# Two expert stages: products from high and low parts in float32r, and squares on ScalarE

## What was changed

Every product of the two expert stages is made from a high and a low part. The high part of a value is a copy of it in float32r, the low part is what the copy leaves, also in float32r, and a product is high x high + high x low + low x high, three float32r matmuls into the same PSUM bank. The parts of the input are made once per stage; the high part of a chunk's weights is made by ScalarE and the low part by GpSimd, two chunks ahead. VectorE reads the up product from PSUM and applies ReLU (layer 1: the bias) and the routing weight in one instruction. In layer 0 that weight is now the square root of the routing weight, ScalarE squares the result twice (once as the float32r high part, once in float32), and VectorE subtracts the two; GpSimd's square is gone. In layer 1 ScalarE writes the high part of the ReLU and VectorE the low part. The lag of the down product goes from 3 to 5 units, and the last turn of the loop is unrolled.

```diff
 (project_and_route, ScalarE)
-    e.copy(c["cT"][:, :], c["bank"][3][0:E, 0:GROUP]).then_inc(...)
+    e.activation(c["cT"][:, :], c["bank"][3][0:E, 0:GROUP], ACT.Sqrt if layer == 0 else ACT.Identity).then_inc(...)
 (experts)
-    TURNS, UT, LAG, RING, BUFS = (NCH + OFF) // CPT, CPT * GROUPS, 3, 4, 4
+    TURNS, UT, LAG, RING, BUFS, UPS = (NCH + OFF) // CPT, CPT * GROUPS, 5, 8, 4, 4
+    AHEAD, SPLIT_AT = 2, GROUPS - 1
...
-            if not (first and w < START + 4):
-                e.wait_ge(S["relu"], u - 3)
-            e.matmul(bank[UP + w % 4][:, 0:GROUP], wu[w // GROUPS % BUFS][:, :], xT[:, k, :], start=True, stop=True).then_inc(S["up_ps"], 1)
+                e.wait_ge(S["w_high"], f + 1)
+            if not (first and w < START + UPS):
+                e.wait_ge(S["weighted"], u - UPS + 1)
+            e.matmul(up_bank(w), wH[b][:, 0, :], xH[:, k, :], start=True, stop=False)
+            e.matmul(up_bank(w), wH[b][:, 0, :], xL[:, k, :], start=False, stop=False)
+            if k == 0:
+                e.wait_ge(S["w_low"], f + 1)
+            e.matmul(up_bank(w), wL[b][:, 0, :], xH[:, k, :], start=False, stop=True).then_inc(S["up_ps"], 1)
             if not (first and w < START + LAG):
                 down(e, u - LAG, (w - LAG) % UT)

         def down(e, u, w):
-            e.wait_ge(done, u + 1)
-            e.matmul(bank[ACC + w % GROUPS][:, 0:GROUP], wd[w // GROUPS % BUFS][:, :], h2[w % RING][:, :],
-                     start=False, stop=False, skip_group_check=True).then_inc(S["down_ps"], 1)
+            acc, b = bank[ACC + w % GROUPS][:, 0:GROUP], w // GROUPS % BUFS
+            e.wait_ge(S["high"], GROUPS + u + 1)
+            e.matmul(acc, wL[b][:, 1, :], hH[w % RING][:, :], start=False, stop=False, skip_group_check=True)
+            e.matmul(acc, wH[b][:, 1, :], hH[w % RING][:, :], start=False, stop=False, skip_group_check=True)
+            e.wait_ge(S["low"], GROUPS + u + 1)
+            e.matmul(acc, wH[b][:, 1, :], hL[w % RING][:, :], start=False, stop=False, skip_group_check=True).then_inc(S["down_ps"], 1)
+
+        def split_high(e, i, cc):
+            chunk_loaded(e, i, cc)
+            e.copy(wH[cc % BUFS][:, :, :], wu[cc % BUFS][:, :, :]).then_inc(S["w_high"], 1)
+
+        def split_low(e, i, cc):
+            b, f = cc % BUFS, i * CPT + cc - OFF
+            e.wait_ge(S["w_high"], f + 1)
+            e.tensor_tensor(wL[b][:, :, :], wu[b][:, :, :], wH[b][:, :, :].bitcast(F32), ALU.subtract).then_inc(S["w_low"], 1)
+
+        def later_chunk(split, e, i, w, last):
+            cc = w // GROUPS
+            if w % GROUPS == SPLIT_AT and not (last and cc >= CPT - AHEAD):
+                split(e, i + (cc + AHEAD) // CPT, (cc + AHEAD) % CPT)
+
+        def weigh(e, i, w, first):
...
+            e.wait_ge(S["up_ps"], u + 1)
...
+            if layer == 0:
+                e.scalar_tensor_tensor(out=ht[w % UPS][:, :], in0=up_bank(w), scalar=0.0, in1=weight_of(w),
+                                       op0=ALU.max, op1=ALU.mult).then_inc(S["weighted"], 1)
+            else:
...
+                e.scalar_tensor_tensor(out=ht[w % UPS][:, :], in0=up_bank(w), scalar=b1[cc % BUFS][:, :], in1=weight_of(w),
+                                       op0=ALU.add, op1=ALU.mult).then_inc(S["weighted"], 1)
+
+        def square_low(e, u, w, unknown):
+            e.wait_ge(S["squared"], u + 1)
...
+            e.tensor_tensor(hL[w % RING][:, :], h2[w % UPS][:, :], hH[w % RING][:, :].bitcast(F32), ALU.subtract).then_inc(S["low"], 1)
+
+        def relu_low(e, u, w, unknown):
+            e.wait_ge(S["high"], GROUPS + u + 1)
...
+            e.scalar_tensor_tensor(out=hL[w % RING][:, :], in0=ht[w % UPS][:, :], scalar=0.0, in1=hH[w % RING][:, :].bitcast(F32),
+                                   op0=ALU.max, op1=ALU.subtract).then_inc(S["low"], 1)
+
+        def vector_unit(e, i, w, first, last):
+            u = i * UT + w - START
+            weigh(e, i, w, first)
+            if not (first and w == START):
+                low_part(e, u - 1, (w - 1) % UT, not (first and w - 1 < START + RING))
+
+        def scalar_unit(e, i, w, first, last):
+            u = i * UT + w - START
+            later_chunk(split_high, e, i, w, last)
             e.wait_ge(S["weighted"], u + 1)
...
+            if layer == 0:
+                e.activation(hH[w % RING][:, :], ht[w % UPS][:, :], ACT.Square).then_inc(S["high"], 1)
...
+                e.activation(h2[w % UPS][:, :], ht[w % UPS][:, :], ACT.Square).then_inc(S["squared"], 1)
+            else:
+                e.activation(hH[w % RING][:, :], ht[w % UPS][:, :], ACT.Relu).then_inc(S["high"], 1)
+
+        def gpsimd_unit(e, i, w, first, last):
+            later_chunk(split_low, e, i, w, last)
...
 (the start of ScalarE's and of VectorE's program)
+                for k in range(GROUPS):
+                    e.copy(xH[:, k, :], xT[:, k, :]).then_inc(S["high"], 1)
+                    if k < AHEAD:
+                        split_high(e, 0, OFF + k)
...
+                for k in range(GROUPS):
+                    e.wait_ge(S["high"], k + 1)
+                    e.tensor_tensor(xL[:, k, :], xT[:, k, :], xH[:, k, :].bitcast(F32), ALU.subtract).then_inc(S["low"], 1)
```

## What the kernel has to compute

```python
def relu2(x):
    return jnp.square(jax.nn.relu(x))
# c: a token's routing weight for this expert, 0 for most of the 64
def body(acc, ew):
    wu, wd, c = ew
    return (acc + c[:, None] * (relu2(xf @ wu) @ wd), None)
routed, _ = jax.lax.scan(body, jnp.zeros_like(xf), (up_w, down_w, combine.T))
shared = relu2(xf @ shared_up_w) @ shared_down_w
return (routed + shared).reshape(B, S, Hd)
```

```python
mask = jax.nn.softmax(jnp.where(gate >= kth, gate, -jnp.inf), axis=-1)
h = jax.nn.relu(jnp.einsum('bsd,edh->bseh', x, W1) + b1)
y = jnp.einsum('bseh,ehd->bsed', h, W2) + b2
return (y * mask[..., None]).mean(axis=-2)
```

## Baseline

| what | value |
|---|---|
| median of 3 runs | 3390.79 us (3387.59 to 3393.08) |
| span of the profiled execution | 3373.9 us |
| TensorE products, busy | 2622.7 us (78%), 25,656 records |
| TensorE weight loads, busy | 1619.0 us (48%) |
| VectorE, busy | 2072.3 us (61%) |
| ScalarE, busy | 1426.5 us (42%) |
| GpSimd, busy | 1172.3 us (35%) |
| mean granted TensorE clock | 0.857 of full speed |

### Its profile

The page is one execution under the profiler, slowest core; times in us unless marked ns, Lnnn a source line. Parts: engine busy times, 40 slices in busy tenths (PEclk is TensorE's granted clock), DMA queues, the critical chain, the costliest instruction groups (busy, mean ns, idle before and its releaser), DMA issues. The chain is left out here.

```text
span 3373.9 us, 77071 instructions
## 1 busy us (share of the span) xinstructions
PE 2622.7 (78%) x25656; PEld 1619.0 (48%) x25656; DVE 2072.3 (61%) x4033; ACT 1426.5 (42%) x3034; POOL 1172.3 (35%) x1028
## 2 busy tenths in 40 slices
PE   1101799999999996299526761899999999995896
PEld 0100466666666664155214540566666666663453
DVE  7794577777777775644582221677777777775344
ACT  0100355555555553044212224455555555552342
POOL 3664333333333330099405431333333333320000
PEclk6555799999999997599866665899999999996898
DMA  0001555555565552277210013666555555551212
GB/s 20 22 27 41 114 115 111 113 115 110 116 118 113 112 103 62 63 178 175 70 53 14 16 39 94 119 116 116 112 118 113 113 112 113 113 98 51 84 55 62
DMA packets 238357, 304.48 MB, mean 90 GB/s; under 512 B 107103, under 2 KB 174735, under 8 KB 238271
## 3 DMA queue, kind: packets, MB, share of 16 engines
q1 hardware_dynamic: 238279, 303.50, 42.6%
HBM read 127.79 MB, written 28.17 MB: 46 GB/s over the span
## 5 line engine op out<-in xcount | busy, mean ns | idle before, releaser
L702 DVE TENSOR_REDUCE xa_mx<-bank 112x1 f32<-112x500 f32 x1536 | 1040.6, 678 | 488.1 <-PE bank L597 448.9
L649 ACT ACTIVATE xa_probs<-bank 125x448 f32<-125x448 f32 x1536 | 834.7, 543 | 787.9 <-PE bank L554 787.6
L554 PEld LDWEIGHTS bank<-xa_qstack,xa_kstack 98*125 98x125 bf16 x6144 | 597.4, 138 | 117.1 <-issue 4.6
L597 PE MATMUL bank<-xa_kstack,xa_qstack 98*112 98x500 bf16 x1536 | 645.3, 421 | 5.0 <-issue 4.7
L563 PE MATMUL bank<-xa_probs,xa_v 125*32 125x112 f32 x12288 | 614.9, 272 | 8.9 <-ACT xa_probs L649 7.6
L716 POOL TENSOR_TENSOR xa_krest<-xa_kf,xa_kparts 128x500 f32<-128x500 f32 x186 | 210.7, 1133 | 1142.3 <-DVE xa_kparts L691 1108.4
L554 PE MATMUL bank<-xa_qstack,xa_kstack 98*125 98x112 bf16 x6144 | 596.8, 220 | 0.0
L563 PEld LDWEIGHTS bank<-xa_probs,xa_v 125*32 125x32 f32 x12288 | 244.7, 108 | 279.3 <-ACT xa_probs L649 98.0
L1179 DVE TENSOR_TENSOR ex_weighted<-ex_relu,ex_cB 128x448 f32<-128x448 f32 x264 | 176.9, 671 | 250.6 <-ACT ex_relu L1171 227.2
L597 PEld LDWEIGHTS bank<-xa_kstack,xa_qstack 98*112 98x112 bf16 x1536 | 194.4, 127 | 263.0 <-issue 249.2
L538 PE MATMUL bank<-xa_ctx,xa_wk 128*128 128x500 f32 x384 | 217.8, 650 | 115.2 <-DMA xa_kstack<-in_key_rows 100.8
(11 more groups left out here) (222 smaller groups left out, 2829.1 us busy)
## 6 DMA issues: line engine op xcount, KB each, us to landing
xa_kstack<-xa_kparts SPq DMA_DIRECT2D x1024, 140.6 KB, 4.1
xa_ctx<-in_ctxT SPq DMA_DIRECT2D x64, 750.0 KB, 4.2
ex_cB<-expert_weights SPq DMA_DIRECT2D x68, 448.0 KB, 5.6
xa_qstack<-query_operands SPq DMA_DIRECT2D x64, 168.0 KB
ex_cB<-expert_weights SPq DMA_DIRECT2D x8, 896.0 KB, 4.3
query_operands<-sa_qx SPq DMA_DIRECT2D x64, 84.0 KB
query_operands<-pr_qx SPq DMA_DIRECT2D x64, 84.0 KB
ex_wu<-in_up SPq DMA_DIRECT2D x66, 64.0 KB, 1.8
```

The lines of the kernel that those rows point to most:

```text
L554: m = e.matmul(bank[SCORES + k][0:CH, c * Q:(c + 1) * Q], ks[b][:, j, lo:lo + CH], qs[b][:, j, :], start=True, stop=True)
L597: e.matmul(bank[k][0:Q, 0:KB], qs[b][:, j, :], ks[b][:, j, k * KB:(k + 1) * KB], start=True, stop=True).then_inc(S["max_ps"], 1)
L649: e.activation(pt[k][:, :, :], bank[SCORES + k][0:CH, 0:CB * Q].rearrange("p (c q) -> p c q", c=CB), ACT.Exp).then_inc(S["probs"], 1)
L702: e.tensor_reduce(mx3[w % 2][:, k:k + 1], bank[k][0:Q, 0:KB], AX, ALU.max).then_inc(S["bank_max"], 1)
```

## Forecast, written ahead of the run

ScalarE was to bound the first expert stage at 1.37 us a unit, VectorE the second at 1.31. Savings of 18 and 24 us, less some 8 us, gave 34 us net: 3357 us, range 3322 to 3395.

## On the chip

The kernel now needs 1.7% less time.

| | before | changed |
|---|---|---|
| median | 3389.19 us (4 runs, 3386.71 to 3393.08) | 3329.68 us (4 runs, 3327.15 to 3334.65) |
| ratio to before | | 0.9831, 95% interval 0.9815 to 0.9847 |
| span of the profiled execution | 3373.9 us | 3326.4 us (its device time 3328.17 us) |
| stage of experts, layer 0 | 223.2 us | 203.0 us |
| stage of experts, layer 1 | 210.6 us | 172.2 us |

What follows compares the result with a forecast made beforehand.

Steps and rivals of the forecast that it cites:

- TensorE then no longer ends last: Both expert stages: six float32r products take about 1.12 us a unit (448 tokens through one chunk), so TensorE stops setting the pace.
- 1.25 us, about 1.31 with waits: Both expert stages: VectorE's two 448-column operations a unit, each priced at 625 ns; they set the second stage's pace.
- 24 us: Second expert stage (layer 1): saving forecast from 128 units going from 1.50 to 1.31 us each.
- The price of a float32r product: Both expert stages: assumed half a float32 record of about 0.375 us, so six products take about 1.12 us a unit.
- The rival: Both expert stages: whole-record products or halved clock, 2.24 us a unit, 195 us lost, about 3585 us; chance of slower 0.18.
- 18 us: First expert stage (layer 0): saving forecast from 136 units going from 1.50 to 1.37 us each.
- ScalarE's two squares and its share of the weight copies: First expert stage: two squares of at most 633 ns plus a quarter weight copy, about 1.37 us a unit.
- leaves the transfers little slack: Expert stages: weight chunks must be in place two chunks ahead for the split; nothing was counted for it.
- The 8 us for beginnings and roots: Allowance of some 8 us, taken off the savings, for splitting inputs and first weights and for the square roots.
- it leaves the path: First expert stage: GpSimd, whose squaring at 1489 ns ran level with TensorE, no longer limits; no separate saving given.

## Afterwards

### Why the prediction was right in direction and too small

The forecast was 3357 us in a range from 3322 to 3395 us, faster with a chance of 0.74. The measured 3329.68 us lies in the range; the gain was 59.5 us where 34 us were forecast.

**The main cause of the gain** is that TensorE, which held both expert stages before at 1.50 us a unit, needs less time for six float32r products than for four float32 records, and still sets the pace where nothing else is in the way: 0.20 us a product against 0.375 us a record, 1.21 us a unit in layer 1. With the float32 products put back alone, and all other parts of the change kept, the two stages took 225.5 and 209.8 us, as before the change (223.2 and 210.6 us).

**The failed step: "TensorE then no longer ends last", with VectorE at "1.25 us, about 1.31 with waits".** The forecast took the recorded duration of a VectorE operation, 625 ns, for the time that it keeps the engine. In layer 1 of the changed kernel the two operations are recorded as 681 and 642 ns long, 1.32 us in sum, and yet a unit takes 1.21 us, since one starts before the other's record has ended. TensorE, which had no gap in 130 us, still ended last. With two of the six products left out, layer 1 fell from 172.2 to 161.5 us; VectorE was then the engine without a gap, and showed its own price: 4.51 us a chunk of four units, 1.13 us a unit. An operation recorded as 0.61 us was followed by the next after 0.53 us, one of 0.68 us after 0.59 us. The Trainium skill, in "Perfetto Trace Analysis", section "Optimizing Scalar/DVE Operations", says that a profiled duration holds the overhead of an operation about twice, because half of it overlaps with the next instruction. The trace agrees that a part overlaps, here 0.08 and 0.09 us. The two stages gave 58.6 us, 24.6 us more than forecast. Layer 1 is 14.4 us of that (38.4 us in place of 24 us), and this step is nearly all of it: 128 units at 1.21 in place of 1.31 us are 13 us.

**The price of a float32r product** was an assumption, half a float32 record, 0.187 us. It came out at 0.20 us, 8% more. The rival, a whole record or half the clock and so 2.24 us a unit, did not happen in the steady parts, where the granted clock was 1.00. It did happen for a moment at the start of layer 0: there the clock was at 0.50 until about 1444.5 us (before the change until about 1435 us), and 15 products after TensorE's stop started 0.37 us apart. From these numbers that cost an estimated 2.6 us.

**Layer 0: a fair total from wrong terms, and so luck.** Forecast were 18 us there, with ScalarE's two squares and its share of the weight copies at 1.37 us a unit, less part of 8 us for splitting the inputs and the first weights and for the square roots; measured were 20.2 us. A unit took 1.32 us, and ScalarE's two squares were not what held it: each is recorded as 562 to 575 ns, and the next operation starts 0.47 to 0.55 us after it where ScalarE has no gap. The forecast said that the split two chunks ahead leaves the transfers little slack, and counted nothing for that. This is the term that mattered: in 140 us of the steady part ScalarE waited 13.7 us for routing-weight transfers, at a DMA share of 0.87. With about half of those bytes left out it waited 2.3 us, a chunk fell from 5.28 to 4.86 us and layer 0 from 203.0 to 188.5 us. The wait alone proves little: with the float32 products put back it was 30.1 us and cost nothing, since TensorE had no gap. With the split one chunk ahead instead of two, layer 0 fell to 193.5 us, mostly at its start, and a chunk only to 5.17 us. So the transfers are shown as what held layer 0; whether by their rate or by the short time left for them stays open.

**The 8 us for beginnings and roots**, an allowance for the splitting of the inputs and the first weights and for the square roots, were not all there. The routing stage with the square roots took 96.1 us after 96.3 us. Layer 1 reached its first product 12.2 us after its first transfer was issued, 12.6 us before the change. Layer 0 paid: TensorE stopped for 3.75 us after its first two units, while the input's later groups waited behind the second chunk's weights on ScalarE, the granted clock came up about 6.5 us later in the stage than before the change, and ScalarE waited a further 3.86 us for the fifth chunk's transfers, the first into buffers used before.

**GpSimd's square had to go as well.** Before, GpSimd at 1489 ns stood level with TensorE, and the forecast only said that it leaves the path. With the float32 square back on GpSimd, layer 0 took 241.6 us, longer than before the change (223.2 us). Its trace shows why: VectorE's new subtraction took up to 1.29 us under a running square in place of 0.62 us, and GpSimd then idled 41.0 us for the weighing queued behind it. That the square left GpSimd was no gain by itself, as the run with the float32 products put back shows, but without it the cheaper products, in this arrangement, bought nothing in layer 0.

### What to carry to other kernels

Price a stream of operations on one engine by the distance between their starts in a busy stretch, and not by their recorded durations; on VectorE two operations recorded as 1.29 us together cost 1.13 us. When a product is made cheaper, look at once for what was timed by the old pace: here the transfers, which cost nothing at 6.0 us a chunk, held layer 0 at 5.28 us, and it lost 14.5 us when about half of their bytes were left out. Work that left an engine level with the bottleneck earned nothing alone here, yet it let the other half of the change earn.

### What the runs showed of the hardware

- A float32r product of 128x128 weights and 448 columns started 0.20 us after the one before at full clock and 0.37 us after it at a granted clock of 0.50. At full clock a weight load of 0.19 us ran beside each. A float32 product of that size, before the change, was two records and 0.75 us.
- VectorE's subtraction of two tiles in SBUF took 1.18 to 1.29 us in all 67 cases where it started under a GpSimd square, and 0.62 us in the mean of the other 69, while VectorE's weighing with one operand in PSUM stayed at 0.61 us. The Trainium skill, in "SBUF — State Buffer", section "Who interferes with whom", says that a VectorE instruction with two SBUF inputs contends with a GpSimd instruction that reads SBUF, and one with at most one such input, outside its two-port modes, does not. The trace agrees on both.
- GpSimd was held up in turn. With the square put back, the 68 squares that started under a running VectorE subtraction took 1.24 to 1.33 us, the other 68 took 0.93 us; the mean was 1091 ns. In the kernel before, the 124 GpSimd products that started under VectorE's multiplication of two SBUF tiles took 1.44 to 1.61 us, the other 12 took 1.13 us. So of the mean of 1489 ns, which was taken as the price of the operation when the square was put back, an estimated 0.36 us was waiting. Why it took 1.13 us with two different tiles and 0.93 us with the same tile as both operands was not tried.
